# One comparison makes the pair one-hots of eight small items, and every half of 256 nodes picks its item width by two costs

## The diff under test

Items of eight nodes are gone. For each half (256 nodes) the plan works out two costs for every width, one of VectorE and one of PE, and takes the width whose larger cost is least. Consecutive items of one width form a lot of at most eight items (at most four of four nodes each); a lot is the unit in which both one-hots are made, handed to PE and given back, over three buffers. For lots of two-node and one-node items, one `tensor_tensor` compares the pair keys of the whole lot, with the cells laid out as rows of two; the keys are stored twice side by side for this. Four-node items keep one `tensor_scalar` each. The search for edges works in sets of 15 chunks, some of its rows lie in other tiles, and the loads of `src` and `dst` into SBUF start after that search. ScalarE stores the columns of a chunk ahead of the wait for an octet.

```diff
-ITEM_COST = {8: 14, 4: 10, 2: 9, 1: 8}
+ITEM_COST = {4: (31, 16), 2: (19, 8), 1: (14, 6)}
+NODE_COST = 4
 
 Item = namedtuple("Item", "half octet at width d0 k")
 Octet = namedtuple("Octet", "half index quads begin end")
-Batch = namedtuple("Batch", "begin end need")
+Lot = namedtuple("Lot", "begin end width")
...
-    for width in ITEM_COST:
+    for width, (vector, tensor) in ITEM_COST.items():
         items = [Item(half, (d0 - lo) // OCTET, (d0 - lo) % OCTET, width, d0, k)
                  for d0 in range(lo, hi, width) for k in range(items_for(d0, width))]
-        cost = len(items) * ITEM_COST[width]
+        cost = max(len(items) * vector, len(items) * tensor + (hi - lo) * NODE_COST)
...
-def plan_batches():
-
-
-    batches, unit_at, unit, holder = [], [], 0, [0] * RING
-    for o in OCTETS:
-        size = units_of(ITEMS[o.begin])
-        number = -(-(o.end - o.begin) * size // UNITS_PER_BATCH)
-        step = -(-(o.end - o.begin) // number)
...
-            batches.append(Batch(begin, end, need))
-    return batches, unit_at
-
-
-BATCHES, UNIT_AT = plan_batches()
-BATCH_FROM = {b.begin: n for n, b in enumerate(BATCHES)}
-BATCH_TO = {b.end - 1: n for n, b in enumerate(BATCHES)}
...
-LOTS, LOT_BUFFERS = 8, 3
...
-    return 0 if last < 0 else 1 + next(k for k, b in enumerate(BATCHES) if b.begin <= last < b.end)
+LOT_CELLS, LOTS, LOT_BUFFERS = 4 * QCOLS, 8, 3
+
+SINGLE = 4
+
+KEY_RING = 4 * P
+
+
+def plan_lots():
+    lots, n = [], 0
+    while n < len(ITEMS):
+        width = ITEMS[n].width
+        end = min(n + LOTS, n + LOT_CELLS // (width * BLOCKS), n - n % KEY_RING + KEY_RING, len(ITEMS))
+        end = next((k for k in range(n, end) if ITEMS[k].width != width), end)
+        lots.append(Lot(n, end, width))
+        n = end
+    return lots
+
+
+LOT_LIST = plan_lots()
+LOT_FROM = {lot.begin: k for k, lot in enumerate(LOT_LIST)}
+LOT_OF = [k for k, lot in enumerate(LOT_LIST) for n in range(lot.begin, lot.end)]
+
+MARKS = sorted({lot.end - 1 for lot in LOT_LIST} | {o.end - 1 for o in OCTETS})
+MARK_AT = {n: k + 1 for k, n in enumerate(MARKS)}
...
-SETS = [(0, 1), (1, 2)] + [(c, min(c + 12, CHUNKS)) for c in range(2, CHUNKS, 12)]
+SETS = [(0, 1), (1, 2)] + [(c, min(c + 15, CHUNKS)) for c in range(2, CHUNKS, 15)]
+
+NEAR = SETS[-1][0]
...
-        LO_AT = RING * QCOLS
+        LO_AT = LOT_BUFFERS * LOT_CELLS
-        key_ring = spare[:, 0:LO_AT]
+        LOT_IOTA_AT = IOTA_AT + QCOLS
+        RUN_AT = LOT_IOTA_AT + LOTS * P
+        key_ring = spare[:, 0:LO_AT].rearrange("p (s c) -> p s c", s=LOT_BUFFERS)
-        iota_key = spare[:, IOTA_AT:IOTA_AT + OCTET * BLOCKS]
+        iota_key = spare[:, IOTA_AT:LOT_IOTA_AT]
-        iota_lots = tmp_row[:, SLOTS:SLOTS + P * LOTS // 2].bitcast(F16).rearrange("p (j n) -> p j n", n=LOTS)
-        key_cols = tmp_row[:, 0:SLOTS]
+        iota_lots = spare[:, LOT_IOTA_AT:RUN_AT].rearrange("p (j n) -> p j n", n=LOTS)
+        key_cols = tmp_row[:, 0:KEY_RING].bitcast(F16).rearrange("p (n e) -> p n e", e=2)
+        single_cols = tmp_row[:, KEY_RING:KEY_RING + SINGLE_CHUNKS * P]
-        near_i = feat_row[:, 0:SLOTS].bitcast(I32).rearrange("p (c e) -> p c e", e=P)
-        near = feat_row[:, 0:SLOTS].rearrange("p (c e) -> p c e", e=P)
+        near_i = feat_row[:, 0:NEAR * P].bitcast(I32).rearrange("p (c e) -> p c e", e=P)
+        near = feat_row[:, 0:NEAR * P].rearrange("p (c e) -> p c e", e=P)
-        d0_row = tmp_row[0:FOLD, 0:SLOTS]
-        k_row = hid_row[0:1, 0:SLOTS]
...
                 sp.dma_start(cols[:, n:n + 1], v).then_inc(s_w, 16)
 
-            sp.dma_start(src_key[:, 0:TILES], src).then_inc(s_load, 16)
-            sp.dma_start(dst_key[:, 0:TILES].bitcast(I32), dst).then_inc(s_load, 16)
             sp.wait_ge(s_ext, 1)
             for n in range(2):
                 sp.dma_start(extremes[n:n + 1, :].rearrange("o (p t) -> p (o t)", p=FOLD), ext[:, n, 0:FC]).then_inc(s_extb, 16)
             sp.wait_ge(s_zero, 2)
             sp.dma_start(counts[WINDOWS - 1, 1, :, :], win_words[1]).then_inc(s_store[1], 16)
+            sp.wait_ge(s_search, len(SETS))
+            sp.wait_ge(s_k, 2)
+            sp.dma_start(src_key[:, 0:TILES], src).then_inc(s_load, 16)
+            sp.dma_start(dst_key[:, 0:TILES].bitcast(I32), dst).then_inc(s_load, 16)
 
...
-                if n % P == 0:
-                    dve.wait_ge(s_cols, n // P + 1)
-                if n in BATCH_FROM and BATCHES[BATCH_FROM[n]].need:
-                    dve.wait_ge(s_used, BATCHES[BATCH_FROM[n]].need)
-                if n % LOTS == 0:
-                    if lot_need(n):
-                        dve.wait_ge(s_used, lot_need(n))
-                    V.tensor_tensor(lo_ring[:, n // LOTS % LOT_BUFFERS, :, :], iota_lots,
-                                    lo_cols[:, n:n + LOTS].rearrange("p (o n) -> p o n", o=1).to_broadcast([P, P, LOTS]), ALU.is_equal)
                 item, lo, key = slot(n)
-                last = V.tensor_scalar(key, iota_key[:, 0:item.width * BLOCKS], key_cols[:, n:n + 1], None, ALU.is_equal)
-                if n in BATCH_TO:
-                    last.then_inc(s_pair, 1)
+                if n in LOT_FROM:
+                    lot, s = LOT_LIST[LOT_FROM[n]], LOT_FROM[n] % LOT_BUFFERS
+                    size = lot.end - n
+                    dve.wait_ge(s_cols, (lot.end - 1) // P + 1)
+                    if LOT_FROM[n] >= LOT_BUFFERS:
+                        dve.wait_ge(s_used, MARK_AT[LOT_LIST[LOT_FROM[n] - LOT_BUFFERS].end - 1])
+                    V.tensor_tensor(lo_ring[:, s, :, 0:size], iota_lots[:, :, 0:size],
+                                    lo_cols[:, n:lot.end].rearrange("p (o n) -> p o n", o=1).to_broadcast([P, P, size]), ALU.is_equal)
+                    if item.width != SINGLE:
+                        cells = item.width * BLOCKS
+                        of = slice(n % KEY_RING, n % KEY_RING + size)
+                        V.tensor_tensor(key_ring[:, s, 0:size * cells].rearrange("p (n j e) -> p n j e", n=size, e=2),
+                                        iota_key[:, 0:cells].rearrange("p (o j e) -> p o j e", o=1, e=2).to_broadcast([P, size, cells // 2, 2]),
+                                        key_cols[:, of, :].rearrange("p n (o e) -> p n o e", o=1).to_broadcast([P, size, cells // 2, 2]),
+                                        ALU.is_equal).then_inc(s_pair, 1)
+                if item.width == SINGLE:
+                    last = V.tensor_scalar(key, iota_key, single_cols[:, n:n + 1], None, ALU.is_equal)
+                    if n == lot.end - 1:
+                        last.then_inc(s_pair, 1)
...
                 act.wait_ge(s_turned, c + 1)
                 A.copy(lo_cols[:, c * P:(c + 1) * P], turn_ps[:, c % 2, 0, :])
-                A.copy(key_cols[:, c * P:(c + 1) * P], turn_ps[:, c % 2, 1, :]).then_inc(s_cols, 1)
+                if c < SINGLE_CHUNKS:
+                    last = A.copy(single_cols[:, c * P:(c + 1) * P], turn_ps[:, c % 2, 1, :])
+                if c >= SINGLES // P:
+                    at = c * P % KEY_RING
+                    last = A.copy(key_cols[:, at:at + P, :], turn_ps[:, c % 2, 1, :].rearrange("p (n o) -> p n o", o=1).to_broadcast([P, P, 2]))
+                last.then_inc(s_cols, 1)
...
                     if turn >= 2:
                         act.wait_ge(s_insum, turn - 1)
-                act.wait_ge(s_used, BATCH_TO[o.end - 1] + 1)
+                for at in range(o.begin, o.end):
+                    if at in TURN_BEFORE:
+                        columns(TURN_BEFORE[at])
+                act.wait_ge(s_used, MARK_AT[o.end - 1])
                 d0 = o.index * OCTET
                 counted = octet_ps[n % 2][:, 0:o.quads, 0:QCOLS].rearrange("p q (c b) -> p b q c", b=BLOCKS)
                 A.activation(win_counts[o.half % 2][:, :, d0:d0 + o.quads * QUAD].rearrange("p b (q c) -> p b q c", c=QUAD), counted,
                              ACT.Copy, scale=UNIT_COUNT, saturate=False).then_inc(s_evac, 1)
-                for at in range(o.begin, o.end):
-                    if at in TURN_BEFORE:
-                        columns(TURN_BEFORE[at])
                 if o.index == IN_AFTER and turn:
...
-                    if i in BATCH_FROM:
-                        pe.wait_ge(s_pair, BATCH_FROM[i] + 1)
+                    if i in LOT_FROM:
+                        pe.wait_ge(s_pair, LOT_FROM[i] + 1)
                     item, lo, key = slot(i)
-                    for q in range(item.at // QUAD, item.at // QUAD + units_of(item)):
-                        at = item.at % QUAD * BLOCKS
-                        cells = min(item.width, QUAD) * BLOCKS
-                        more = (q - item.at // QUAD) * QCOLS
-                        last = M(octet_ps[n % 2][:, q, at:at + cells], lo, key[:, more:more + cells], start=fresh[q],
-                                 stop=True, skip_group_check=True)
-                        fresh[q] = False
-                    if i in BATCH_TO:
```

(119 more changed lines are left out.)

2 lines of the change are left out of this document (removed).

## The computation

```python
dst = minimum(int(12500 * uniform(400000) ** 2), 99999)    # sorted
out_norm, in_norm = rsqrt(max(out_degree, 1)), rsqrt(max(in_degree, 1))
for W, b in ((W0, b0), (W1, b1), (W2, b2)):                # first stack
    agg = segment_sum((h * out_norm)[src], dst) * in_norm
    h = elu(agg @ W + b)
x = layernorm(x + h)
msg = relu(x[src] + edge_attr @ W_edge.T + b_edge)         # second stack
h = x + segment_sum(msg, dst)
h = relu(batchnorm(h @ W1.T + b1)) @ W2.T + b2
return layernorm(x + h)
```

## Where the time went without the edit

| what | value |
|---|---|
| median of three runs | 6446.53 us |
| the profiled execution | 6450.82 us |
| its span in the trace | 6449.1 us |
| PE matmuls, busy | 5397.2 us (84%) |
| VectorE, busy | 4675.9 us (73%) |
| ScalarE, busy | 2313.7 us (36%) |
| GpSimd, busy | 3568.3 us (55%) |
| counting stage | from about 122 to 2200 us of the span |
| items, by pair comparisons in the trace | 1031 of 8 nodes, 2546 of 4, 2048 of 2 |

### Its profile

One profiled execution on the slowest core, in us unless ns is written; L12 is line 12 of the kernel. 1 busy time (PEld: TensorE's weight loads), 2 busy tenths in 40 slices (PEclk: granted clock), 3 DMA queues, 4 the chain that ended last, 5 costly groups with the idle time before them and its releaser, 6 DMA issues.

```text
span 6449.1 us, 114582 instructions
## 1 busy us (share of the span) xinstructions
PE 5397.2 (84%) x38849; PEld 3248.0 (50%) x38893; DVE 4675.9 (73%) x18312; ACT 2313.7 (36%) x4022; POOL 3568.3 (55%) x3789
## 2 busy tenths in 40 slices
PE   5899997889987799999999999477787777777773
PEld 4456665556654455555555544244444444444442
DVE  4777789999999855565656622488888877777774
ACT  1776776787542100000000111243344433333331
POOL 7411112223220077777777777777777777777770
PEclk9999999999999999999999999799999988889885
DMA  2522223333211378888898987111111111111110
GB/s 81 228 96 98 83 87 114 137 119 135 86 63 52 109 264 286 279 267 278 273 274 271 281 299 260 35 44 44 43 44 43 44 41 41 41 41 41 41 39 20
DMA packets 434117, 825.45 MB, mean 128 GB/s; under 512 B 159529, under 2 KB 262981, under 8 KB 426709
## 3 DMA queue, kind: packets, MB, share of 16 engines
q1 hardware_dynamic: 305508, 713.91, 32.5%
q0 software_dynamic: 113632, 78.58, 5.5%
q10 hardware_dynamic: 14400, 25.61, 1.4%
HBM read 618.43 MB, written 199.35 MB: 127 GB/s over the span
## 4 chain that ended last, share of the span: by engine, by line
PE 37%; POOL 32%; DVE 15%; issue 11%; ACT 4%; DMA 1%; POOLq 0%; ACTq 0%; DVEq 0%
POOL rows_f L1058 26%; PE banks L2103 19%; DVE rows_f L1313 10%; PE banks L2025 7%; POOL sorted_recs L1023 5%; PE banks L1987 5%; DVE rows_f L1310 3%; ACT wide L1790 3%; PE banks L1994 2%; PE banks L2078 1%; PE banks L2085 1%; PE banks L2051 1%; PE banks L2335 1%; POOL tmp L934 1%; POOL hid L936 1%
## 5 line engine op out<-in xcount | busy, mean ns | idle before, releaser
L1058 POOL DMA_INDIRECT rows_f<-table,src_key x1725 | 1661.3, 963 | 525.5 <-issue 525.5
L1023 POOL DMA_INDIRECT sorted_recs<-onehot,rows x1280 | 1238.8, 968 | 533.4 <-issue 394.1
L1790 ACT ACTIVATE wide<-banks 128x784 fp8e4<-128x784 f32 x1563 | 1256.6, 825 | 737.3 <-PE banks L2025 733.8
L1313 DVE TENSOR_SCALAR rows_f<-rows_f,tmp 128x392 f16<-128x392 f16 (+2 forms) x5625 | 1409.5, 320 | 127.6 <-PE banks L2025 119.9
L2025 PE MATMUL banks<-rows_f 128*128 128x392 f16 (+1 forms) x6656 | 1237.6, 307 | 132.9 <-DVE rows_f L1313 124.5
L978 POOL DMA_INDIRECT onehot<-edge_runs_dram,rows_f x352 | 389.2, 1106 | 1447.5 <-DVE onehot L1166 1304.0
L2103 PE MATMUL banks<-wide,rows_f 128*128 128x512 fp8e4 (+1 forms) x4900 | 1127.4, 375 | 17.4 <-issue 12.2
L2025 PEld LDWEIGHTS banks<-rows_f 128*128 128x128 f16 x6656 | 858.6, 146 | 440.0 <-issue 163.1
L1987 PE MATMUL banks<-wide,onehot 128*128 128x392 fp8e4 x3125 | 792.6, 334 | 106.9 <-ACT wide L1790 98.7
L2192 PE MATMUL banks<-w_edge_blk,rows 80*128 80x320 f32 x690 | 293.6, 510 | 605.2 <-DVE rows_f L1610 523.9
L2103 PEld LDWEIGHTS banks<-wide,rows_f 128*128 128x128 f16 x4900 | 434.0, 98 | 396.0 <-issue 39.6
(11 more groups left out here) (334 smaller groups left out, 7046.6 us busy)
## 6 DMA issues: line engine op xcount, KB each, us to landing
wide<-counts SPq DMA_DIRECT2D x504, 896.0 KB
counts<-wide SPq DMA_DIRECT2D x50, 3136.0 KB, 9.8
rows_f<-table,src_key POOLq DMA_INDIRECT x1725
sorted_recs<-onehot,rows POOLq DMA_INDIRECT x1280
sorted_recs<-rows SPq DMA_DIRECT2D x28, 640.0 KB
rows<-attr_dram SPq DMA_DIRECT2D x345, 40.0 KB
onehot<-edge_recs_dram SPq DMA_DIRECT2D x143, 90.0 KB
agg_a<-attr_dram ACTq DMA_DIRECT2D x50, 250.0 KB
```

The lines of the kernel that those rows point to most:

```text
L1023: G.indirect_dma_start(out=sorted_recs[:, :], out_offset=bass.IndirectOffsetOnAxis(ap=keys_of(t, t + 1).bitcast(I32), axis=0), in_=taken[g ...
L1058: G.indirect_dma_start(out=g_rows[:, n % ROW_RING, k, :], out_offset=None, in_=table32[:, :], in_offset=bass.IndirectOffsetOnAxis(ap=src_k ...
L1313: last = V.tensor_scalar(key, iota_key[:, 0:item.width * BLOCKS], key_cols[:, n:n + 1], None, ALU.is_equal)
L1790: A.activation(win_counts[o.half % 2][:, :, d0:d0 + o.quads * QUAD].rearrange("p b (q c) -> p b q c", c=QUAD), counted, ACT.Copy, scale=UN ...
```

## A guess before measuring

VectorE was taken to limit the dense nodes, the loop of PE and evacuation the sparse ones. Gains of 118, 72 and 87 us, less about 8 us before the stage, gave about 270 us: 6175 us, range 6080 to 6280 us.

## Timing with the edit

New time over old: 0.9715, so faster.

The changed kernel takes 6261.49 us (median of four runs, 6258.85 to 6265.05) against 6446.02 us, a ratio of 0.9715 (95% interval 0.9698 to 0.9732): 185 us less. The prediction of 6175 us, with 6080 to 6280 us as its range, holds the time near the upper end, with 271 us of gain forecast. The profiled execution took 6262.04 us and its span is 6259.9 us, 189 us less than the span before.

What follows compares the result with a forecast made beforehand.

Steps and rivals of the forecast that it cites:

- The dense end: Densest nodes, at the end of the counting stage: would go from about 627 to 540 us, 87 us less.
- The sparse halves: Counting stage ahead of its densest nodes: octets fall to 0.92 us, from 1.15 (118 us won) or 1.06 (72 us won).
- the 0.92 us: Forecast time of an octet in the counting stage with faster keys, no lower because PE and the evacuation are close.
- The 14 halves that lost their eight-node items: In the counting stage, some 515 octets with eight-node items would go from 1.06 to 0.92 us, 72 us less.
- The start: Before the counting stage: fifteen more chunks to search, unpack and turn would add about 8 us.
- The first octets: Beginning of the counting stage: these octets would keep their form, with no gain or loss counted.
- The rival: Key comparison over rows of two cells runs at half rate, kernel ends near 6640 us; chance of slower 0.11.

## Afterwards

### Why the prediction held in total, and which terms were wrong

**The main cause.** The kernel became 185 us faster because VectorE, which sets the pace for the densest 2560 nodes, now makes the one-hots of an item in less than half the time: eight four-node items came every 2.45 us before, eight one-node items come every 1.08 us. By the kernels' plans 3120 items now stand there instead of 2111, and still that end of the counting stage fell from 679 to 495 us. VectorE was busy for 675 of the 679 us and is for 484 of the 495. The other terms nearly cancel: the stage starts 54 us later, its sparse part takes 55 us less. What comes after the stage is unchanged within 3 us.

**The dense end: right in cause, half the size.** The prediction put it at 627 us before and 540 us after, a gain of 87 us. It took 679 and 495 us. The 679 us hold one half of 256 nodes with eight-node items that took 57.5 us and that the prediction had counted with the sparse ones. The 495 us come mainly from VectorE's true rhythm. The prediction added durations of records (0.155 us for a one-node item), while the records of instructions in a row overlap: eight one-node items came every 1.07 to 1.09 us, 0.135 us an item, and a half of 256 nodes took 38 us with its unpacking. With the narrow items kept and one comparison for each item put back, this end took 766 us and the kernel 6567 us, slower than before the change. With the comparison kept and one-node items left out, it took 577 us and the kernel 6327 us. So the comparison for eight items is the cause, and one-node items pay only with it: they give 82 of the 185 us. The other 103 us came with two-node items; what one comparison would give with the four-node items of before, no run shows.

**The sparse halves: the wrong limit.** The prediction took 1.15 us for an octet in the halves that had two-node items and 1.06 us in those that had eight-node items (the trace before has 1.14 and 1.18), and let both fall to 0.92 us with faster keys, a gain of 190 us over 30 halves. It was 64 us. In the 16 halves that had two-node items before as well, the faster keys bought next to nothing: the middle one of their times was 34.4 us before and 33.8 us after. Two limits lay close together there: VectorE was busy (the third sum of each line) for 572 of 584 us before and for 415 of 541 us after, and the pace hardly changed.

```profile
935.00:1519.20 584.20, 479.28 (x4722) 333.02 (x4723) 572.43 (x2432) 438.15 (x673) 139.69 (x124) 0.97 0.35 123
```

```profile
977.10:1517.90 540.80, 469.51 (x4710) 331.36 (x4710) 414.98 (x593) 439.34 (x675) 164.04 (x129) 1.00 0.36 127
```

The mean of 1.15 us an octet was not the price of VectorE's keys; it held other work that VectorE does once (one half took 58.0 us; after the change that work falls into another half, which took 64.1 us). Some 24 of the 43 us won in these halves are this work having moved to the 14 halves ahead of them.

**What held the sparse halves.** PE and ScalarE waited for each other: PE stopped for the evacuation that had only just begun, then ScalarE for PE's next items, 1.76 us for two octets. VectorE, now faster, waited for PE 291 us over the stage, after 195 us before. With PE's out-degree sums moved back by one octet, so that it needs an evacuation that began earlier, a two-node half fell from 33-34 to 28-30 us and the kernel to 6090.55 us, 171 us less. The step that failed in the prediction is the 0.92 us: it took the engines' own work as the floor, and it had noted that PE and the evacuation were close without asking in which order they wait. As the change stands, an octet takes 1.03 to 1.06 us in these halves; with the sums moved it takes 0.88 to 0.93 us, so the work itself does allow the 0.92.

**The 14 halves that lost their eight-node items.** They went from 37.6 to 33.0 us each where nothing else disturbs, 64 us in all, close to the 72 us forecast. That closeness is luck in part: the forecast had 515 octets fall from 1.06 to 0.92 us, and 448 fell from 1.18 to 1.03 us. Of the 64 us, 31 us went to the once-only work that moved in, and some 12 us to work that falls into four other halves, so 21 us are left. With one comparison for each item put back such a half, undisturbed, takes 34.0 to 35.8 us. So of the 4.6 us won in each, 1.0 to 2.8 us are the comparison's, and the rest came with the narrower items in their lots. The traces offer a reason that no run isolates: four products of 392 columns for an octet became four of 196, and their four weight loads take 0.48 us instead of 0.65 us.

**The start: 8 us forecast, 54 us measured.** The prediction counted PE's and VectorE's extra chunks and left out that GpSimd writes the two rows of item numbers, cell by cell, ahead of everything. 7525 items instead of 5625 made each row 20 us longer, and PE waited for both (60.6 and 119.5 us, against 40.2 and 78.5 us). With the zero cells of the second row set by memsets the stage started 33 us sooner and the kernel took 6226.66 us, 35 us less. The trace before showed it: the chain of work that ended last begins with these two rows (start, length).

```profile
4.73 35.46 POOL tmp L934 x63
40.23 38.20 POOL hid L936 x68
```

**The first octets.** They were to keep their time and took 9 us more. In two of their halves (36.4 and 36.9 against 32.0 us) VectorE stops to search a larger set of 15 chunks, 5.8 us for one, with less in hand for PE than before; that this is the reason was not tested.

**The rival.** The slower case rested on rows of two cells being compared at half the rate of the low comparison. It did not come: 784 more cells cost 0.97 - 0.56 = 0.41 us, 1.9 cells a nanosecond. Its price was added up wrong as well: its own terms (1.27 us an octet, 730 us for the dense end, 8 us at the start) give some 280 us more, about 6725 us and not 6640, and 1568 cells at half the rate of 0.67 ns a cell are 2.1 us and not 1.8. The Trainium skill (VectorE: DVE Perf Modes, "What auto-detection actually checks") has a two-source operation take two elements a cycle where every tensor has 16-bit elements and step one. The trace agrees in that rows of only two cells, with a step of one inside them, run at 1.9 cells a nanosecond, no slower than the low comparison, for which 512 more cells cost 0.69 - 0.43 = 0.26 us.

So the total stayed inside the range by luck as much as by reason, as the errors partly cancelled: 126 us too little won in the sparse halves, 46 us lost at the start, 9 us in the first octets, and 98 us more won at the dense end, together 83 us.

### What to carry to other kernels

Before an engine's faster work is given a value, look in the timeline at who waits there: where two engines wait for each other in turn, a third one's speed is worth little, and moving one dependent step back by one round can be worth nearly as much as the whole change (171 beside 185 us here). Cut a stage where its limit changes, and take the clean repeats from it, not the mean, which holds one-off work. When the number of items grows, follow the items to what builds their lists, however small its share of the chain (1% for each of the two rows before).

### What the runs showed of the hardware

- An `iota` on GpSimd over 128 cells of 32 bits took 1.09 us on 125 partitions and 1.08 us on one, some 8 ns a cell. A memset of 4480 such cells on one partition took 3.82 us, 0.85 ns a cell, nearly ten times less.
- The length of a VectorE record is not its price in a row of instructions: `tensor_tensor` of 1024 and 784 cells have records of 0.69 and 0.56 us and follow each other every 1.07 us, and eight `tensor_scalar` of 98 cells take 1.24 us from start to the next instruction, 0.155 us each.
